# A transformer layer's row stage: the product for v moved between the weights' transposes and the values, v in four buffers

## The chip, the cores and the metric

The kernel runs on one core of one Trainium2 chip. The metric is the device time of one execution in microseconds (us). Durations of instructions are in us or, where marked, ns.

## What is computed

A MetaFormer layer on x of shape [8, 64, 64, 256]: attention along the rows and then along the columns of each image, plus a 5x5 depthwise convolution of v, and after it a feed-forward layer with 8 experts. Cut to what matters here:

```python
def conv_ref(x, ...):              # x normalised over its channels
    q = x @ Wq.T + bq
    k = (x @ Wk.T + bk) * scaling
    v = x @ Wv.T + bv
    lepe = depthwise_conv_5x5(v, Wlepe) + blepe
    qr, kr, vr = (t.reshape(B, H, W, 8, 32) for t in (q, k, v))
    attn_w = softmax(einsum('bhqnd,bhknd->bhnqk', qr, kr) + mask_w)
    v1 = einsum('bhnqk,bhknd->bhqnd', attn_w, vr)       # along the rows
    attn_h = softmax(einsum('bqwnd,bkwnd->bwnqk', qr, kr) + mask_h)
    out = einsum('bwnqk,bkwnd->bqwnd', attn_h, v1)      # along the columns
    return (out.reshape(B, H, W, C) + lepe) @ Wo.T + bo
...
x = x + conv_ref(layernorm(x)); t = x + ffn_of_the_chosen_expert(layernorm(x))
```

## The kernel before

The kernel has four stages. The **row stage** normalises x, makes q, k and v and computes v1, the attention along the rows; then come the convolution of v, the **column stage** with the output product and the routing, and the experts. Only the row stage is touched by the change.

The row stage runs 128 steps, 16 for each of 8 images. A step is four image rows, that is 256 tokens in two tiles of 128. The engines work on different steps at the same time, each by its own list (the function by_rows of each engine). TensorE in step s does scores(s), the transposes of the exponentials of step s-1 (weights_T), the transposes of x for step s+2, the values of step s-1, and the products for q, k and v of step s+2. Each product is 12 matmuls of fp32r: high and low parts of x and of the weights, three terms (the low part of x comes third). ScalarE (ACT) copies the transposed exponentials from PSUM (take_weights_T, L856), takes the high part of the transposed x (L872), moves q and k of step s+1 out of PSUM with their biases (L880, L885), and makes the 16 exponentials of step s (L849). VectorE (DVE) takes the statistics of x for step s+3 (L1068), adds the masks to the scores (L1035), takes the low part of x (L1150), the maxima (L1042), normalises the values of step s-1 (L1048, L1050), moves v of step s+1 out of PSUM with its bias (L1165) and centres x for step s+3 (L1076). In every second step it also splits a piece of the experts' weights (L1179, L1180). GpSimd (POOL) adds the bias of the output to x and computes the inverse deviations.

All loads and stores of this stage are issued by one queue, SP, in one order for each step: in odd steps the split weights and the next piece of them (L438, L439, L430 or L433); x for step s+4 (L455); x with its bias (L460, two); q and k of step s+1 (L466, L469); v1 of step s-1 (L475, two); v of step s+1 (L484, four).

On TensorE, ACT and DVE the first and last images are written out and the six between are a loop over images of 16 written-out steps; SP and POOL have no loop here. An engine's order is fixed by its list; between engines there are only semaphores. x_in, xn, r_q, r_k, v_st and v1_st have two buffers each; r_sc, r_ex, r_exT, xT_high and xT_low have one, and the transposed exponentials and the values share the PSUM tile ps_t.

## Time and profile before

| | us |
|---|---|
| median of 3 runs | 4749.78 (4748.46 to 4751.4) |
| the profiled execution | 4760.86 |
| its span, first to last instruction | 4759.1 |
| TensorE busy / DVE / ACT / POOL in the span | 4093.4 / 3188.1 / 2601.0 / 2171.5 |

A row of a table by stretches gives the us in which each engine was busy there. In a chain of waits each piece is the work that the end waited for; "issue" is time for which the profile shows no work. A timeline gives the start, the duration, the engine, the line (L642 is line 642 of the kernel), what is written and read, how many instructions are merged, and in brackets how long the engine stood before it and what released it. PE is TensorE, PEld its weight load, SPq the queue of SP's DMA issues.

### The profile page before, as it was taken

How to read it: one execution, taken by the hardware profiler on the slowest of the kernel's cores; microseconds unless marked ns; L12 is line 12 of the kernel's file. 1: busy time of each engine (PE TensorE's matmuls, PEld its weight loads, DVE VectorE, ACT ScalarE, POOL GpSimd, SP SyncE). 2: the span in 40 equal slices, each digit the busy share in tenths (PEclk: the TensorE clock that was granted, in tenths of full speed). 3: DMA queues.
4: the chain of work that ended last, by engine and by line, in shares of the span. 5: the costliest groups of instructions: out<-in, count | busy, mean ns of one | idle time of the engine just before them, and what ended most of it. 6: DMA issues, size and time to landing. Idle time of an engine off the chain costs nothing.

```text
span 4759.1 us, 140278 instructions
## 1 busy us (share of the span) xinstructions
PE 4093.4 (86%) x55380; PEld 3738.4 (79%) x55380; DVE 3188.1 (67%) x6028; ACT 2601.0 (55%) x6569; POOL 2171.5 (46%) x2266
## 2 busy tenths in 40 slices
PE   6989888989798868787778881899999999999996
PEld 6888877878787757677767781888888898988995
DVE  5777776777543346676667672677777777777775
ACT  4767666767632257666656670444444454544443
POOL 2222222222100035576657677356556565665665
PEclk9999999999899879998889895999999999999998
DMA  6777777777689986545655552032122313132000
GB/s 178 219 203 214 202 200 200 216 202 214 176 185 314 255 213 206 173 129 183 189 176 144 172 136 101 25 109 96 61 83 76 109 45 113 43 112 104 9 0 1
DMA packets 834068, 688.28 MB, mean 145 GB/s; under 512 B 385464, under 2 KB 790352, under 8 KB 825024
## 3 DMA queue, kind: packets, MB, share of 16 engines
q1 hardware_dynamic: 738656, 510.49, 37.7%
q0 software_dynamic: 60000, 127.81, 8.0%
q10 hardware_dynamic: 34816, 41.95, 3.6%
q8 instruction: 385, 6.31, 0.6%
q14 instruction: 211, 1.73, 0.1%
HBM read 637.40 MB, written 292.67 MB: 195 GB/s over the span
## 4 chain that ended last, share of the span: by engine, by line
PE 67%; issue 10%; DMA 9%; DVE 6%; POOL 5%; SPq 2%; ACT 1%; DVEq 0%; POOLq 0%; ACTq 0%
PE ps_t L826 12%; PE ps_s L809 12%; PE ps_p L685 8%; PE ps_s L618 5%; PE ps_t L630 5%; PE ps_t L642 5%; PE ps_p L692 4%; PE ps_p L751 4%; PE ps_p L719 3%; DMA tok_g<-slot_table,slots_of 3%; DMA gate_logits<-lg_st 2%; PE ps_p L650 2%; PE ps_s L719 2%; PE ps_t L719 2%; PE ps_p L764 1%
## 5 line engine op out<-in xcount | busy, mean ns | idle before, releaser
L826 PE MATMUL ps_t<-w2x,h_high 128*128 128x256 f32 x4544 | 846.6, 288 | 30.8 <-DVE h_low L1313 30.8
L826 PEld LDWEIGHTS ps_t<-w2x,h_high 128*128 128x128 f32 x4544 | 719.6, 194 | 43.3 <-DVE h_low L1313 36.9
L826 PE MATMUL ps_t<-w2x,h_low 128*128 128x256 f32 x2272 | 647.3, 285 | 0.0
L968 ACT ACTIVATE h_raw<-ps_s,w1x 128x512 f32<-128x512 f32 x568 | 392.1, 690 | 450.4 <-PE ps_s L809 434.3
L809 PE MATMUL ps_s<-fT_high,w1x 128*128 128x512 f32 x2272 | 618.6, 394 | 6.8 <-DMA w1x<-w_halves,weights_of 2.9
L1313 DVE TENSOR_TENSOR h_low<-h_raw,h_high 128x512 fp32r<-128x512 f32 x568 | 383.2, 687 | 337.6 <-ACT h_high L971 337.6
L849 ACT ACTIVATE r_ex<-r_sc,r_max 128x64 f32<-128x64 f32 x2048 | 504.3, 335 | 79.7 <-DVE r_max L1042 79.7
L849 ACT ACTIVATE c_ex<-c_sc,c_max 128x64 f32<-128x64 f32 x2048 | 501.7, 335 | 33.5 <-DVE c_max L1042 32.2
L809 PEld LDWEIGHTS ps_s<-fT_high,w1x 128*128 128x128 f32 x2272 | 422.5, 188 | 101.4 <-issue 8.4
L1506 POOL DMA_INDIRECT xg<-out,tok_g x300 | 316.4, 1055 | 404.6 <-DVE yo L1301 218.2
L1430 POOL TENSOR_TENSOR xb_st<-x_in,bo_sb 128x512 f32<-128x512 f32 x128 | 167.2, 1307 | 683.7 <-DMA x_in<-in_x 683.7
L826 PEld LDWEIGHTS ps_t<-w2x,h_low 128*128 128x128 f32 x2272 | 439.5, 193 | 0.0
L957 ACT ACTIVATE fT_high<-ps_p 128x512 fp32r<-128x512 f32 x144 | 78.4, 597 | 536.8 <-PE ps_p L791 536.8
L971 ACT ACTIVATE h_high<-h_raw 128x512 fp32r<-128x512 f32 x568 | 359.1, 632 | 18.0
L809 PE MATMUL ps_s<-fT_low,w1x 128*128 128x512 f32 x1136 | 356.1, 395 | 0.0
L1553 POOL DMA_INDIRECT out<-yo,tok_s x284 | 288.8, 1017 | 86.5 <-issue 86.5
L1460 POOL COPY c_q<-big 128x512 f32<-128x512 f32 x128 | 138.7, 1084 | 377.9 <-issue 376.3
L1415 POOL DMA_INDIRECT slot_table<-r_pair,r_slot_i x256 | 260.0, 1015 | 72.8 <-issue 70.2
L856 ACT ACTIVATE r_exT<-ps_t 128x1024 f32<-128x1024 f32 x128 | 131.1, 1024 | 265.0 <-PE ps_t L630 265.0
L751 PE MATMUL ps_p<-wo_sb,oT_sb 128*128 128x256 f32 x1024 | 261.2, 400 | 11.7 <-issue 11.2
L1406 POOL TENSOR_SCALAR veps<-mv 128x2 f32<-128x2 f32 x256 | 60.8, 237 | 439.5 <-DVE mv L1071 420.4
L809 PEld LDWEIGHTS ps_s<-fT_low,w1x 128*128 128x128 f32 x1136 | 213.7, 188 | 49.4
(188 smaller groups left out, 9467.6 us busy)
## 6 DMA issues: line engine op xcount, KB each, us to landing
band<-in_bands ACTq DMA_DIRECT2D x128, 320.0 KB, 5.8
v_rows<-v_st SPq DMA_DIRECT2D x256, 132.0 KB, 3.5
v_in<-v_rows SPq DMA_DIRECT2D x128, 264.0 KB
x_in<-in_x SPq DMA_DIRECT2D x128, 256.0 KB, 3.8
xb_rows<-xb_st SPq DMA_DIRECT2D x256, 128.0 KB, 3.5
q_cols<-r_q SPq DMA_DIRECT2D x128, 256.0 KB, 3.0
k_cols<-r_k SPq DMA_DIRECT2D x128, 256.0 KB, 3.6
lepe_rows<-big SPq DMA_DIRECT2D x64, 512.0 KB, 10.1
```

The costliest lines, as they stand in the source:

```text
L685: last = nc.tensor.matmul(ps_p[bank][:, ST * m:ST * m + ST], wt[part][:, c, P * m:P * m + P], x_[:, c, :], start=(k + m == 0), stop=(k == ...
L719: last = nc.tensor.matmul(bank[:, :, to], band[:, g % T_RING, ch % GROUP, P * (BLOCKS - 1 - blk):P * (BLOCKS - blk)], v_ch[:, :, of], star ...
L751: last = nc.tensor.matmul(ps_p[1][:, C * t:C * t + C], oT_sb[:, e, P * t:P * t + P], wo_sb[:, e, :], start=(e == 0), stop=(e == 1))
L809: last = nc.tensor.matmul(ps_s[:, f % 2, :], w1_hl[par][w_][:, c, P * f:P * f + P], x_[:, c, :], start=(k == 0), stop=(k == 3 * KC - 1))
L826: last = nc.tensor.matmul(ps_t[:, C * i:C * i + C], x_[:, f, rows], w2_hl[par][w_][:, f, :], start=(k == 0), stop=(k == 3 * FB - 1))
L849: last = nc.scalar.activation(ex[:, line, :], sc[:, line, :], ACT.Exp, bias=mx[:, line:line + 1])
L968: nc.scalar.activation(h_raw[:, f, :], ps_s[:, f % 2, :], ACT.Relu, bias=b1_sb[par][:, f:f + 1]).then_inc(relu_done, 1)
L971: nc.scalar.activation(h_high[:, f, :], h_raw[:, f, :], ACT.Copy).then_inc(h_high_done, 1)
L1313: nc.vector.tensor_tensor(h_low[:, f, :], h_raw[:, f, :], h_high[:, f, :].bitcast(F32), ALU.subtract).then_inc(h_low_done, 1)
L1415: nc.gpsimd.indirect_dma_start(out=slot_t, out_offset=bass.IndirectOffsetOnAxis(ap=r_slot_i[:, t:t + 1], axis=0), in_=r_pair[:, t, :], in_ ...
L1506: nc.gpsimd.indirect_dma_start(out=xg[n % RING][:, i, :], out_offset=None, in_=out_t, in_offset=bass.IndirectOffsetOnAxis(ap=tok_g[:, n % ...
L1553: nc.gpsimd.indirect_dma_start(out=out_t, out_offset=bass.IndirectOffsetOnAxis(ap=tok_s[:, par, i:i + 1], axis=0), in_=yo[par][:, i, :], i ...
```

## The change

TensorE's order in a step becomes: the transposes of x for step s+2, scores of step s, the transposes of the exponentials of step s-1, the product for v of step s+2, the values of step s-1, the products for q and k of step s+2. The wait for the low part of x moves from q's product to v's. ACT copies the transposed exponentials after q and k instead of ahead of everything. DVE takes the low part of x before the masked scores, moves v of step s+2 out of PSUM (before: of step s+1), and normalises the values after x is centred. ACT and DVE wait for k's product, now the last to read xT_high and xT_low, before they overwrite them. v_st has four buffers in place of two, with four semaphores for their stores, and v's bias add waits for the values of three steps back. SP issues the four stores of v ahead of the two of v1. The bias of the convolution, bl_sb, is no longer loaded at the start: it lies in memory that the row stage uses, and SP loads it when the row stage's stores have landed; DVE waits for it ahead of the convolution.

```diff
@@ class Step
+    def quad(self):
+        return self.s % 4
...
+    def lap(self):
+
+        return self.b * (STEPS // 4) + self.s // 4
...
-            bl_sb = sba("bl_sb", [P, C])
...
-                v_st = sbr("v_st", [P, 2, TT, 2, VCOLS, PARITY])
+                v_st = sbr("v_st", [P, 4, TT, 2, VCOLS, PARITY])
...
+                bl_sb = conv_only.enter_context(nc.sbuf_tensor("bl_sb", [P, C], F32))
...
-        v_stored = [sem(f"v_stored{n}") for n in range(2)]
+        v_stored = [sem(f"v_stored{n}") for n in range(4)]
...
-            for dst, src in ((bv_sb, bv), (bo_sb, bo), (gb_sb, gate_b), (bl_sb, blepe)):
+            for dst, src in ((bv_sb, bv), (bo_sb, bo), (gb_sb, gate_b)):
...
@@ -468,6 +477,14 @@
                     need(sp, k_done, q.index + 1)
                     sp.dma_start(k_t[:, :, cols].rearrange("c p n -> p c n"), r_k[:, q.par]
                                  ).then_inc(qk_stored[q.par], 16)
+                q = s.plus(1)
+                if q.valid:
+                    need(sp, v_done, q.index + 1)
+                    spots = bass.ds(q.index * TT, TT)
+                    for k in range(SLICES):
+                        to = big[:, k, spots, :] if k < 2 else v_t[k - 2, :, spots, :]
+                        sp.dma_start(to, v_st[:, q.quad, :, k // 2, KEY_DIM // 2 * (k % 2):KEY_DIM // 2 * (k % 2 + 1), :]
+                                     .rearrange("p t d n -> p t (d n)")).then_inc(v_stored[q.quad], 16)
                 q = s.plus(-1)
                 if q.valid:
                     need(sp, o_done, q.index + 1)
@@ -475,25 +492,20 @@
                         sp.dma_start(lines_by_column(v1_t, q)[:, :, PARITY * VCOLS * e:PARITY * VCOLS * (e + 1)],
                                      v1_st[64 * e:64 * e + 64, q.par].rearrange("p l d n -> p l (d n)")
                                      ).then_inc(v1_stored[q.par], 16)
-                q = s.plus(1)
-                if q.valid:
-                    need(sp, v_done, q.index + 1)
-                    spots = bass.ds(q.index * TT, TT)
-                    for k in range(SLICES):
-                        to = big[:, k, spots, :] if k < 2 else v_t[k - 2, :, spots, :]
-                        sp.dma_start(to, v_st[:, q.par, :, k // 2, KEY_DIM // 2 * (k % 2):KEY_DIM // 2 * (k % 2 + 1), :]
-                                     .rearrange("p t d n -> p t (d n)")).then_inc(v_stored[q.par], 16)
 
             straight_steps(4, 1, by_rows)
 
 
             sp.wait_ge(o_ready, LAST)
             sp.wait_ge(o_done, LAST)
+            for n in range(4):
+                sp.wait_ge(v_stored[n], 64 * (LAST // 4))
             for n in range(2):
-                sp.wait_ge(v_stored[n], 64 * (LAST // 2))
                 sp.wait_ge(v1_stored[n], 32 * (LAST // 2))
                 sp.wait_ge(qk_stored[n], 32 * (LAST // 2))
                 sp.wait_ge(xb_stored[n], 32 * (LAST // 2))
+            sp.dma_start(bl_sb[:, :], blepe.partition_broadcast(P)).then_inc(bl_load, 16)
+
...
@@ -652,47 +664,45 @@
                 return last
 
             def by_rows(s):
+                ahead, behind = s.plus(2), s.plus(-1)
+                if ahead.valid:
+                    need(pe, xn_ready, ahead.index + 1)
+                    need(pe, xnT_done, ahead.index)
+                    need(pe, xT_low_done, ahead.index)
+                    four_transposes(ps_p[0], xn[:, ahead.par]).then_inc(xT_ready, 1)
                 if s.valid:
                     need(pe, q_done, s.index + 1)
                     need(pe, k_done, s.index + 1)
                     scores(s.index, r_q[:, s.par], r_k[:, s.par])
-                q = s.plus(-1)
-                if q.valid:
-                    weights_T(q.index, r_ex)
-                q = s.plus(2)
-                if q.valid:
-                    need(pe, xn_ready, q.index + 1)
-                    need(pe, xnT_done, q.index)
-                    need(pe, xT_low_done, q.index)
-                    four_transposes(ps_p[0], xn[:, q.par]).then_inc(xT_ready, 1)
-                q = s.plus(-1)
-                if q.valid:
-                    need(pe, v_done, q.index + 1)
-                    values(q.index, r_exT, v_st[:, q.par])
-                q = s.plus(2)
-                if q.valid:
-                    need(pe, xnT_done, q.index + 1)
-
-                    terms = [(0, xT_high, c) for c in range(KC)] + [(1, xT_high, c) for c in range(KC)] + [
-                        (0, xT_low, c) for c in range(KC)]
+                if behind.valid:
+                    weights_T(behind.index, r_ex)
+
+                terms = [(0, xT_high, c) for c in range(KC)] + [(1, xT_high, c) for c in range(KC)] + [
+                    (0, xT_low, c) for c in range(KC)]
+                if ahead.valid:
+                    need(pe, xnT_done, ahead.index + 1)
+                    need(pe, v_done, ahead.index)
+                    for k, (part, x_, c) in enumerate(terms):
+                        if k == 2 * KC:
+                            need(pe, xT_low_done, ahead.index + 1)
+                            settle(pe)
+                        for t in range(TT):
+                            last = nc.tensor.matmul(ps_p[3][:, C * t:C * t + C], x_[:, c, P * t:P * t + P],
+                                                    wv_hl[part][:, c, :], start=(k + t == 0),
+                                                    stop=(k == 3 * KC - 1 and t == 1))
+                    last.then_inc(v_ready, 1)
+                if behind.valid:
+                    need(pe, v_done, behind.index + 1)
+                    values(behind.index, r_exT, v_st[:, behind.quad])
+                if ahead.valid:
                     for bank, wt, taken, ready in ((1, wq_hl, q_done, q_ready), (2, wk_hl, k_done, k_ready)):
-                        need(pe, taken, q.index)
+                        need(pe, taken, ahead.index)
                         for k, (part, x_, c) in enumerate(terms):
-                            if bank == 1 and k == 2 * KC:
-                                need(pe, xT_low_done, q.index + 1)
-                                settle(pe)
                             for m in range(KC):
                                 last = nc.tensor.matmul(ps_p[bank][:, ST * m:ST * m + ST],
                                                         wt[part][:, c, P * m:P * m + P], x_[:, c, :],
                                                         start=(k + m == 0), stop=(k == 3 * KC - 1 and m == 1))
                         last.then_inc(ready, 1)
-                    need(pe, v_done, q.index)
-                    for k, (part, x_, c) in enumerate(terms):
-                        for t in range(TT):
-                            last = nc.tensor.matmul(ps_p[3][:, C * t:C * t + C], x_[:, c, P * t:P * t + P],
-                                                    wv_hl[part][:, c, :], start=(k + t == 0),
-                                                    stop=(k == 3 * KC - 1 and t == 1))
-                    last.then_inc(v_ready, 1)
 
             looped_steps(pe, 2, 1, by_rows, settle)
...
@@ -862,13 +872,10 @@
                 nc.scalar.activation(rp[:, :, :], rl[:, :, :], ACT.Exp).then_inc(r_exp, 1)
 
             def by_rows(s):
-                q = s.plus(-1)
-                if q.valid:
-                    take_weights_T(q.index, r_exT)
                 q = s.plus(2)
                 if q.valid:
                     need(act, xT_ready, q.index + 1)
-                    need(act, v_ready, q.index)
+                    need(act, k_ready, q.index)
                     nc.scalar.activation(xT_high[:, :, :].rearrange("p c t -> p (c t)"), ps_p[0][:, :], ACT.Copy
                                          ).then_inc(xnT_done, 1)
                 q = s.plus(1)
@@ -885,13 +892,17 @@
                         last = nc.scalar.activation(r_k[:, q.par, c, :], ps_p[2][:, ST * c:ST * c + ST],
                                                     ACT.Identity, bias=bk_sb[:, c:c + 1], scale=SCALING)
                     last.then_inc(k_done, 1)
+                q = s.plus(-1)
+                if q.valid:
+                    take_weights_T(q.index, r_exT)
                 if s.valid:
                     exps(s.index, r_sc, r_ex, r_max)
...
@@ -1140,30 +1151,24 @@
                 if q.valid:
                     need(dve, x_load[q.par], 16 * (q.turn + 1))
                     stats(x_in[:, q.par], 0, TT, stat1)
-                if s.valid:
-                    masked(s.index, 0, r_sc)
                 q = s.plus(2)
                 if q.valid:
                     need(dve, xnT_done, q.index + 1)
-                    need(dve, v_ready, q.index)
+                    need(dve, k_ready, q.index)
                     settle(dve)
                     nc.vector.tensor_tensor(xT_low[:, :, :].rearrange("p c t -> p (c t)"), ps_p[0][:, :],
                                             xT_high[:, :, :].rearrange("p c t -> p (c t)").bitcast(F32),
                                             ALU.subtract).then_inc(xT_low_done, 1)
                 if s.valid:
+                    masked(s.index, 0, r_sc)
                     maxima(s.index, r_sc, r_max)
-                q = s.plus(-1)
-                if q.valid:
-                    need(dve, v1_stored[q.par], 32 * q.turn)
-                    normalised(q.index, r_rec, v1_st[:, q.par, :, 0:KEY_DIM, :].rearrange(
-                        "p (t r) d n -> p t r n d", r=2))
-                q = s.plus(1)
+                q = s.plus(2)
                 if q.valid:
                     need(dve, v_ready, q.index + 1)
-                    need(dve, v_stored[q.par], 64 * q.turn)
-                    need(dve, o_ready, q.index - 1)
+                    need(dve, v_stored[q.quad], 64 * q.lap)
+                    need(dve, o_ready, q.index - 3)
                     nc.vector.tensor_tensor(
-                        v_st[:, q.par, :, :, 0:KEY_DIM, :].rearrange("p t e d n -> p t e (d n)"),
+                        v_st[:, q.quad, :, :, 0:KEY_DIM, :].rearrange("p t e d n -> p t e (d n)"),
                         ps_p[3][:, :].rearrange("p (t e c) -> p t e c", t=TT, e=2),
                         bv_sb[:, :].rearrange("p (e c) -> p e c", e=2).unsqueeze(1).broadcast_to([P, TT, 2, P]),
                         ALU.add).then_inc(v_done, 1)
@@ -1172,6 +1177,11 @@
                     need(dve, rstd1, q.index + 1)
                     need(dve, xT_ready, q.index - 1)
                     centred(xn[:, q.par], x_in[:, q.par], 0, TT, xn_ready)
+                q = s.plus(-1)
+                if q.valid:
+                    need(dve, v1_stored[q.par], 32 * q.turn)
+                    normalised(q.index, r_rec, v1_st[:, q.par, :, 0:KEY_DIM, :].rearrange(
+                        "p (t r) d n -> p t r n d", r=2))
                 if s.valid and s.s % 2 == 0:
                     need(dve, w_load, 16 * s.turn + 16)
                     need(dve, w_stored, 32 * s.turn)
@@ -1183,6 +1193,7 @@
...
+            dve.wait_ge(bl_load, 16)
```

The waits for v_stored at the end of the row stage on the other engines are widened to four in the same way.

## Rows read from the trace of the kernel before

**Rows 1.** Stretches: us, busy us of each engine (instructions), granted clock, DMA share, GB/s.

```profile
60.00:200.00 140.00, 128.31 (x2687) 118.87 (x2688) 105.23 (x211) 105.06 (x336) 34.47 (x45) 1.00 0.75 212
```

**Rows 2.** Chain of waits over one step: start us, us, what.

```profile
847.74 1.09 PE ps_s L618 x64
848.83 1.02 PE ps_t L630 x8
849.85 0.44 PE ps_p L650 x4
850.29 0.72 issue
851.01 1.22 PE ps_t L642 x64
...
855.39 1.63 PE ps_p L692 x12
857.01 1.09 PE ps_s L618 x64
```

**Rows 3.** Timeline, DVE and ACT in the same step: start us, us, work.

```profile
847.61 0.75 DVE L1068 BATCH_NORM_STATS2 stat<-x_in 128x6 f32<-128x256 f32 x2
...
849.00 1.23 DVE L1035 TENSOR_TENSOR r_sc<-ps_s,masks 128x1024 f32<-128x1024 f32 x1 [0.36 <-PE ps_s L618]
...
849.89 1.02 ACT L856 ACTIVATE r_exT<-ps_t 128x1024 f32<-128x1024 f32 x1 [1.76 <-PE ps_t L630]
...
850.81 0.59 ACT L872 ACTIVATE xT_high<-ps_p 128x512 fp32r<-128x512 f32 x1
...
851.29 0.84 ACT L880 ACTIVATE r_q<-ps_p,bq_sb 128x256 f32<-128x256 f32 x2
...
851.64 0.69 DVE L1150 TENSOR_TENSOR xT_low<-ps_p,xT_high 128x512 fp32r<-128x512 f32 x1 [1.42 <-ACT xT_high L872]
...
852.25 1.21 DVE L1042 TENSOR_REDUCE r_max<-r_sc 128x16 f32<-128x1024 f32 x1
...
853.49 3.94 ACT L849 ACTIVATE r_ex<-r_sc,r_max 128x64 f32<-128x64 f32 x16 [0.63 <-DVE r_max L1042]
```

**Rows 4.** Groups by line, TensorE, 40 to 1280 us: work | busy, mean | idle before.

```profile
L642 PE MATMUL ps_t<-v_st,r_exT 64*64 64x33 f32 x8192 | 157.3, 240 | 93.2 <-issue 93.2
```

**Rows 5.** The chain of waits where TensorE's loop jumps back.

```profile
809.97 4.18 issue
...
815.28 3.13 issue
```

**Rows 6.** Timeline of SP's issues, parts: start us, us, line, transfer.

```profile
74.69 0.40 SPq L455 DMA_DIRECT2D x_in<-in_x  x1
...
114.03 0.45 SPq L455 DMA_DIRECT2D x_in<-in_x  x1
...
212.55 0.41 SPq L455 DMA_DIRECT2D x_in<-in_x  x1
...
709.38 1.38 SPq L438 DMA_DIRECT2D w_halves<-w_high  x1
```

**Rows 7.** DMA, 60:200 us (packets, MB, share), then 709.0:709.5 us (tenths in 40 slices).

```profile
q8 instruction: 21, 0.34, 1.3%
...
DMA  9766653320100900000000000001345579899588
...
q8 instruction: 1, 0.02, 12.0%
```

**Rows 8.** The loads of x (L455), 60 to 1260 us.

```profile
DMA to landing us min/median/max: 2.8/3.8/6.1
```

**Rows 9.** SP's waits, 60 to 1260 us: in total, times, longest.

```profile
SPq L475 <- DVE v_st L1050: 58.9, 63, 1.9
```

**Rows 10.** Timeline at the two ends of the row stage, in brackets idle before.

```profile
47.18 0.71 PE L685 MATMUL ps_p<-xT_high,wq_high 128*128 128x256 f32 x4 [1.51 <-ACT r_q L880]
...
1291.48 1.03 DVE L1190 TENSOR_TENSOR big<-ps_s,bl_sb 128x512 f32<-128x512 f32 x1 [15.10 <-PE ps_s L719]
```

More of the change, by code:

```diff
@@ L58, in par @@
         return self.s % 2
+    @property
+    def quad(self):
+        return self.s % 4
+    @property
+    def lap(self):
+        return self.b * (STEPS // 4) + self.s // 4
     @property
@@ L316, in metaformer_kernel @@
         o_ready, o_done = sem("o_ready"), sem("o_done")
-        band_blank = sem("band_blank")
+        band_blank, bl_load = sem("band_blank"), sem("bl_load")
         band_load = [sem(f"band_load{n}") for n in range(T_RING)]
@@ L355, in metaformer_kernel @@
             sem(n) for n in ("fT_ready", "fT_done", "h_ready", "relu_done", "f_ready", "y_taken", "yo_ready"))
-        CONST_DMAS = 5 + 2 + 4 + 8
+        CONST_DMAS = 5 + 2 + 3 + 8
         LOGITS_BACK, SHIFT, EXPS, PROBS, EXPERTS, COUNTS, SUMS = 6, 7, 8, 9, 10, 11, 12
@@ L702, in _ @@
             pe.wait_ge(band_blank, 2)
-            for n in range(2):
-                pe.wait_ge(v_stored[n], 64 * (LAST // 2))
+            for n in range(4):
+                pe.wait_ge(v_stored[n], 64 * (LAST // 4))
             for ch in range(C):
@@ L891, in _ @@
             looped_steps(act, 2, 1, by_rows, settle)
+            for n in range(4):
+                act.wait_ge(v_stored[n], 64 * (LAST // 4))
             for n in range(2):
-                act.wait_ge(v_stored[n], 64 * (LAST // 2))
                 act.wait_ge(v1_stored[n], 32 * (LAST // 2))
@@ L1441, in _ @@
                 pool.wait_ge(qk_stored[n], 32 * (LAST // 2))
-                pool.wait_ge(v_stored[n], 64 * (LAST // 2))
                 pool.wait_ge(v1_stored[n], 32 * (LAST // 2))
+            for n in range(4):
+                pool.wait_ge(v_stored[n], 64 * (LAST // 4))
             nc.gpsimd.memset(band[0:64, :, :, KERN * 64:BLOCKS * P], 0.0).then_inc(band_blank, 1)
```

## The prediction

> **What bounds the kernel now.** I read the stretches first (which stage the edit touches and how full its engines are), then the chain of waits over one step, then the timelines of ScalarE (ACT), VectorE (DVE) and the issuing queue SP. The edit lies in the row stage, 128 steps between about 44 and 1276 us. There TensorE is busy 128.3 of 140 us at full granted clock, and the DMA engines 0.75 of the time [rows 1]. The chain over one step [rows 2] is TensorE alone: scores 1.09 us, weights' transposes 1.02, the transposes of x 0.44, a gap of 0.72, values 1.22, q and k 3.16 (with 0.05 before them), v 1.63; the next scores start 857.01 - 847.74 = 9.27 us later. The gap is the one thing in it that is no work. The values wait there for ACT's copy of the transposed weights, which starts 0.04 us after the transposes end and takes 1.02 [rows 3]; only the 0.44 us of x's transposes cover it. Over the stage the gap is 93.2 us [rows 4], 93.2 / 128 = 0.73 a step. Where TensorE's loop over an image jumps back it stands 4.18 + 3.13 us [rows 5]; I count 5 such places, of one pattern.
>
> A second engine is nearly as full, and the page's table of busy time does not show it: SP issues every load and store of this stage in one order. Between the loads of x issued at 74.69 and 212.55 lie 15 steps [rows 6], so 137.86 / 15 = 9.19 us a step, in which SP stood still for 0.36 us in all by the gaps between its issues. So issuing costs SP 9.2 us a step when it never waits, against 9.27 for TensorE.
>
> **The change, part by part.**
>
> TensorE's new order is transposes of x, scores, weights' transposes, v, values, q and k. The same instructions stay: 0.44 + 1.09 + 1.02 + 1.63 + 1.22 + 3.16 = 8.56 us [rows 2]. Removing the gap is worth 0.72 a step at most.
>
> Is the cover enough? I lay the new order out from the start of x's transposes, with the durations of [rows 2, 3]. ACT takes x's high part at 0.48 (the next instruction follows 0.48 later, as 850.81 to 851.29), then copies q and k (0.84 for the two of q, 1.4 in all as they overlap), then the weights from 2.6, when their transposes have ended (0.44 + 1.09 + 1.02), to 3.6; 0.1 later the values may start (851.01 against 849.89 + 1.02). TensorE has the v product until 4.2. So 0.5 us are to spare, and the new wait costs nothing as long as ACT is free at 0.48. DVE takes the low part from 1.4 to 2.1; v needs it for its last third at 3.6. The masked scores then end at 3.2, the maxima at 4.4, the exponentials run until 8.3, and x's next transposes end at 8.56 + 0.44: ACT's and DVE's circle is 7.8 us long and fits. The new waits for k in place of v (ACT and DVE before they overwrite x's transposed copy) are met when the step begins. Behind v's bias on DVE wait the centred x and the normalised values; they end at about 7.4 and are next needed at 8.56 (x) and 10.1 (the transposes into the same bank). v written two steps ahead needs the four buffers and no new wait. A missed cover would cost up to the 0.72 that was gained.
>
> SP's order: the four stores of v go ahead of the two of the attention's lines. v is now done a step early, so the stores start at once; the stores behind them wait for the normalised values at 7.4, about where they stood. Nothing is taken off the queue, so its 9.2 us of issue a step stays, and it becomes the longest chain. Is that price fixed? SP's issues are mostly short, but some are stretched: the load of x at 74.69 takes 0.40, the store of weights at 709.38, as many bytes, 1.38 [rows 6]. In the half microsecond from 709.0 an instruction packet is loaded, and the sixteen DMA engines stand empty for about half of it [rows 7]. So it is the issue that is held up, not the transfers. There are 21 large instruction packets in 15 steps [rows 7], about 1.4 a step, a number that follows the program and not the time; where SP waits anyway a stretch is hidden, so SP looks cheaper in later images. Bounds for a step on SP that never waits: the four steps from 74.69 to 114.03 give 39.34 / 4 = 9.83 [rows 6], and if every stretch were hidden TensorE's 8.56 decides. I take the 15 steps, 9.19, the longest run without waits.
>
> The Trainium skill (Perfetto Trace Analysis, "What "DMA-bound" means") names an issuing sequencer that is solid with DMA slices as one of the ways to be bound, apart from the transfers themselves; the run of 15 steps agrees. By that rule the sum is the one below.
>
> How far may SP fall behind? It loads x four steps ahead. In the new order it does so at about 0.2 in even steps and at 1.9 in odd ones, behind the weights' issues. The load lands 3.8 us later [rows 8], the statistics take 1.0 (0.75 [rows 3] and their aggregate), and x's low part, masked scores and maxima behind them on DVE. If x is issued at 6.5, DVE takes the low part at 2.8 of the next step, ends it at 3.5, and the weights' copy on ACT ends a step later just when v does. Beyond that TensorE stands. So SP may lag 6.5 - 1.9 = 4.6 us. It loses 9.19 - 8.56 = 0.63 a step and reaches that after 7 steps; from there a step is 9.19. Each of the 5 jumps gives SP over 7.3 us to catch up [rows 5], so the lead of 4.6 is had in 6 runs (two images, four of one, two). Gain: 6 x 4.6 + 128 x (9.27 - 9.19) = 27.6 + 10.2 = 38 us. That SP did wait for the normalised values in 63 steps, 58.9 us [rows 9], is the slack this lead uses up.
>
> Ends of the stage: in the first steps two gaps of 1.51 ahead of q go [rows 10], less some 0.8 before v: 2 us. In the last steps ACT copies q and k while it waits for the transposes: 1.4 us (the copies' length). The bias of the convolution, now loaded when the rows end, is first used at 1291.48, after DVE stood for 15.1 us [rows 10]; some 4 of these pass until the last stores have landed, and the rest covers a load of 128 KB where one of 256 KB takes 3.8, at most 6.1 [rows 8]. Without cover it would cost those 4 to 6 us once. The larger fill of v's buffers stands beside the loads of the constants. Sum: 38 + 2 + 1.4 = 42 us.
>
> **The rivals.**
>
> A, the forecast: SP's issue takes TensorE's place. The profiled execution took 4760.9 and the median is 4749.8, 0.2% below; I subtract from the median: 4708 us.
>
> B, TensorE stays the bound: the gap goes in all steps but the last three, 125 x 0.73 = 91 us, less a little that two waits more may cost, 4660. It needs stretches that stay hidden, or a lag that hurts nobody. For it: in half of all steps SP had time to wait for the normalised values [rows 9], so it is not always at 9.2. Against it: where it waits, a stretch falls into the wait, and the wait is what the shorter step takes away. The Trainium skill (DMA: Bandwidth & Descriptors, "Issuing engines are not separate DMA queues") holds the time to issue a DMA to be usually small beside the transfer; by that B would come, and the trace differs here.
>
> C, SP is dearer than 9.19, since it now never rests. Each 0.1 us of pace is 12.8 us over the stage. From 9.43 the gain is under 0.2%; from 9.58 it is a loss of that size; at the 9.83 of the worst four steps, 128 x 0.56 - 27.6 - 3.4 = 41 us slower, 4790. At 9.47 it is 4744.
>
> D, slower, by a new wait: the copy of the weights on ACT now stands behind x's high part and the copies of q and k. If the exponentials of the step before hold ACT up, the values wait for it. The place is the values on TensorE; it decides when ACT is free later than 0.5 + 0.7 us behind my layout, that is if the circle of ACT and DVE is over 9.3 and not 7.8. At 1.35 us late in every step it costs 0.15 x 128 = 19 us, 4769. Against it: ACT is busy 105 of 140 us and DVE the same [rows 1].
>
> **How the numbers follow.** A 0.54, B 0.21, C 0.16, D 0.09. The predicted time is A's, 4708. The range reaches from B's 4660 to 4743, the upper part of A and half of C, and leaves out D, the rest of C and the cases better than B. About 0.2% (9.5 us) is what a measurement can tell from no change. Faster: A, B and a little of C, 0.77; within: most of C, 0.13; slower: D and the end of C, 0.10. A alone would be 4690 to 4728.
>
> **What the changed profile would show.** The gap ahead of the values nearly gone just behind a jump, with steps of 8.6 us, and steps near 9.2 some seven steps later. SP without waits between its issues from there on. DVE's statistics idle for the loads of x for far more than before, and TensorE's idle time moved to v's last third or to the values. In B the steps are 8.6 throughout; in D TensorE idles ahead of the values with ACT as the releaser in every step, also just behind a jump. I am wrong if SP idles and steps are still over 9, or if SP's issue per step falls under 8.6.

## The result, and the profile after

The changed kernel takes 4694.64 us (median of 4 runs, 4679.34 to 4698.65) against 4749.12 for the kernel before; the ratio is 0.9879, 95% interval 0.9854 to 0.9903. So the gain is some 54 us where 42 were forecast, and the time is 13 us below the 4708 on record. The profiled execution has a span of 4696.3 us.

First the stretch of [rows 1], in the kernel after. TensorE is busy 131.19 of 140 us (before 128.31), the DMA engines 0.77 (before 0.75): it moved, but not to the 140 that a TensorE without waits would show.

```profile
60.00:200.00 140.00, 131.19 (x2802) 122.69 (x2801) 109.93 (x219) 108.19 (x345) 34.15 (x46) 1.00 0.77 218
```

The chain of waits shows two kinds of steps. This is one a little behind a jump of TensorE's loop, in the columns of [rows 2]. No issue gap is left in it, and the next transposes of x start 665.54 - 657.36 = 8.18 us later. Against 9.27 before that is 1.09 less, while the gap was only 0.72. (L662 is x's transposes, L630 the scores, L642 the weights' transposes, L690 v, L654 the values, L702 q and k.)

```profile
657.36 0.44 PE ps_p L662 x4
657.80 1.09 PE ps_s L630 x64
658.89 1.02 PE ps_t L642 x8
659.91 1.42 PE ps_p L690 x12
661.34 1.14 PE ps_t L654 x63
662.48 3.06 PE ps_p L702 x24
665.54 0.44 PE ps_p L662 x4
```

Some steps later the chain leaves TensorE. From 835.11 to 908.07 it is SP's issues and nothing else but some 0.05 us between them, 73 us long; then it is a load of x (3.81), its statistics on DVE, the low part of x, and the last third of v's product. Then TensorE has the chain until the loop jumps back (2.72 and 3.34 us, where [rows 5] had 4.18 and 3.13).

```profile
834.37 0.66 DVE xn L1087 x2
835.11 0.58 SPq L469
835.74 0.64 SPq L469
836.41 1.52 SPq L475
...
906.07 1.53 SPq L448
907.64 0.43 SPq L442
908.08 0.05 issue
908.18 3.81 DMA x_in<-in_x
912.00 0.76 DVE stat L1079 x2
...
913.13 0.70 DVE xT_low L1159
913.83 0.14 issue
913.96 0.71 PE ps_p L690 x4
...
927.38 2.72 issue
...
931.28 3.34 issue
```

Both kinds have their part: of the chain from 60 to 1100 us 400 us are SP's issues, 84 loads of x and 394 TensorE's work; in the kernel before 897 are TensorE's and none SP's.

TensorE pays for a late x twice. Here it stands 2.60 us ahead of v's last third, and then the values take 1.93 us where they take 1.2 elsewhere (timeline); between 606 and 615 us the granted clock is 0.62 in the mean, so TensorE is at the lower of its two levels (1.2 GHz) for most of it.

```profile
607.78 1.20 PE L690 MATMUL ps_p<-wv_high,xT_low 128*128 128x256 f32 x4 [2.60 <-DVE xT_low L1159]
608.90 1.93 PE L654 MATMUL ps_t<-v_st,r_exT 64*64 64x33 f32 x64
```

```profile
606.00:615.00 9.00, 7.22 (x90) 6.96 (x91) 6.39 (x14) 3.93 (x16) 2.05 (x3) 0.62 0.81 227
```

Between the first and the last scores the clock falls 15 times, ten of them away from the loop's jumps, for 93 us in all; in the kernel before it was five times, all at the jumps, for 38 us.

TensorE's groups by line over 40 to 1240 us (work, busy, mean, then idle before and what ended it) show the move for the whole stage. Ahead of the values (L654) TensorE stood 93.2 us in [rows 4], now 8.4. It now stands ahead of v (L690), 47.7 us, nearly all of it until DVE has the low part of x.

```profile
L654 PE MATMUL ps_t<-v_st,r_exT 64*64 64x33 f32 x8192 | 161.2, 243 | 8.4 <-issue 8.4
...
L690 PE MATMUL ps_p<-wv_high,xT_low 128*128 128x256 f32 x508 | 86.7, 294 | 47.7 <-DVE xT_low L1159 47.2
```

Who waits for what between 60 and 1200 us (total, times, longest), first in the kernel before, then after. DVE's statistics now wait 171.2 us for x, four times as long.

```profile
DVE stat L1068 <- DMA x_in<-in_x: 43.7, 41, 2.8
```

```profile
DVE stat L1079 <- DMA x_in<-in_x: 171.2, 62, 6.1
```

The loads themselves hardly got slower: the landing times, in the columns of [rows 8], are 4.0 in the median where they were 3.8. So x is late because it is issued late.

```profile
DMA to landing us min/median/max: 2.9/4.0/7.1
```

SP's own waits between 60 and 1200 us in the kernel after. The wait for the normalised values, 58.9 us in 63 places in [rows 9], is 10.0 in 7; all its waits together come to 20.4.

```profile
SPq L492 <- DVE v_st L1061: 10.0, 7, 3.3
SPq L464 <- DVE xn L1087: 6.3, 14, 1.0
SPq L486 <- DVE v_st L1170: 2.4, 6, 0.7
SPq L475 <- ACT r_q L887: 1.4, 2, 1.2
SPq L478 <- ACT r_k L892: 0.3, 1, 0.3
```

The length of the row stage is read from the starts of the first and the last matmul of the scores (line, work, count: duration in ns least/median/most, first and last start). Before it was 1260.5 - 43.9 = 1216.6 us, after 1212.2 - 44.6 = 1167.6, so 49.0 us of the gain are in this stage. This line is shown for all the kernels below.

```profile
L618 PE MATMUL ps_s<-r_k,r_q x8192: 217/217/364, 43.9 to 1260.5; 32*64 32x64 f32 x200
```

```profile
L630 PE MATMUL ps_s<-r_k,r_q x8192: 211/217/365, 44.6 to 1212.2; 32*64 32x64 f32 x200
```

### The profile page after: what moved, and what is told of

The parts are those of the page before. It is cut to its first block, busy times and chain, and to the rows that moved or that the text cites. A ratio compares the mean times of both kernels' runs of the same rounds, so it can differ in the third digit from the quotient of the medians.

```text
span 4696.3 us, 140281 instructions
## 1 busy us (share of the span) xinstructions
PE 4097.5 (87%) x55380; PEld 3760.9 (80%) x55380; DVE 3199.8 (68%) x6028; ACT 2600.0 (55%) x6569; POOL 2176.7 (46%) x2266
## 4 chain that ended last, share of the span: by engine, by line
PE 55%; SPq 12%; DMA 11%; issue 9%; DVE 7%; POOL 5%; ACT 1%; DVEq 0%; POOLq 0%; ACTq 0%
PE ps_t L836 12%; PE ps_s L819 12%; PE ps_p L761 4%; SPq L486 4%; PE ps_s L630 4%; PE ps_t L642 3%; PE ps_p L729 3%; PE ps_p L702 3%; DMA tok_g<-slot_table,slots_of 3%; PE ps_t L654 3%; DMA gate_logits<-lg_st 3%; DMA x_in<-in_x 2%; PE ps_p L690 2%; PE ps_s L729 2%; SPq L492 2%
## 5 line engine op out<-in xcount | busy, mean ns | idle before, releaser
L1426 POOL DMA_INDIRECT slot_table<-r_pair,r_slot_i x256 | 259.9, 1015 | 72.4 <-issue 69.7
L930 ACT ACTIVATE v_run<-big 128x2048 f32<-128x2048 f32 x32 | 119.6, 3739 | 240.9 <-issue 193.8
L1480 POOL TENSOR_TENSOR o<-o,lepe_in 128x512 f32<-128x512 f32 x128 | 162.4, 1269 | 188.9 <-DMA lepe_in<-lepe_rows 146.2
```

The source lines that it names most:

```text
L1426: nc.gpsimd.indirect_dma_start(out=slot_t, out_offset=bass.IndirectOffsetOnAxis(ap=r_slot_i[:, t:t + 1], axis=0), in_=r_pair[:, t, :], in_ ...
```

## The experiments

**Theory A**: the number of SP's issues sets the row stage now, and TensorE set it before. **The rival** in most of the runs: the traffic on the DMA engines, or the latency of x, sets it. In the expectations "six jumps" is a miscount: there are five in which two steps grow to some 13 us. They put SP's work at 9.15 us a step in the changed kernel, 8.39 in e1 and 8.24 in e10; by the rule of the table below it is 9.09, 8.14 and 8.08.

### Take two issues off SP: e1_xb_pool and e2_before_xb_pool

The two stores of x with its bias go from SP to POOL, the bytes stay; in the changed kernel and in the kernel before.

```diff
@@ SP, by_rows
-                q = s.plus(3)
-                if q.valid:
-                    need(sp, xb_ready, q.index + 1)
-                    for h2 in range(2):
-                        sp.dma_start(by_column(xb_t, q, h2), xb_st[64 * h2:64 * h2 + 64, q.par]
-                                     ).then_inc(xb_stored[q.par], 16)
@@ POOL, by_rows
                     inverse_deviation(0, TT, stat1, q.index, 1e-6, eps1, rstd1)
+                    pool.wait_ge(xb_ready, q.index + 1)
+                    for h2 in range(2):
+                        pool.dma_start(by_column(xb_t, q, h2), xb_st[64 * h2:64 * h2 + 64, q.par]
+                                       ).then_inc(xb_stored[q.par], 16)
```

> The changed kernel, with the two stores of xb issued by POOL behind its own statistics instead of by SP; the bytes moved and the order on TensorE stay. In the changed kernel SP is idle 12.9 us in 121 steps of the row stage, so a step is SP's own work, 9.15 us; the two stores of xb are two of its some thirteen issues, about 0.65 us each. Theory A (the row stage is bound by the number of issues that SP makes): SP needs about 7.8 us a step, TensorE becomes the bound again at the 8.20 us that it shows in the steps behind a loop's jump, and the first convolution comes some 110 us earlier: about 4590 us. Rival (the bound is the traffic itself, DMA engines busy 0.77 to 0.78): the bytes are the same, so 4690 to 4700 us. A third way (POOL's issues cost it more than it has to spare, or come late for the next step's xb): slower than 4695.

> The kernel before with the same move of the two stores of xb from SP to POOL. Theory A: before, TensorE's order set the step (9.27 us) and SP had about 105 us to spare in the stage, so SP's relief gives nothing but a few us behind the jumps of the loop: 4735 to 4752 us. Rival (SP's issues bounded the kernel before too, and the order on TensorE gave its gain in another way): 4640 us or less. If POOL is harmed by the issues, it shows here as a time above 4760.

Measured: e1 4662.03 us, ratio 0.9791 (0.9757 to 0.9824) beside 0.9879 for the changed kernel; e2 4762.72, ratio 1.0008 (0.9990 to 1.0026). The ends of the row stage, e1 and then e2:

```profile
L624 PE MATMUL ps_s<-r_k,r_q x8192: 211/217/365, 44.8 to 1182.3; 32*64 32x64 f32 x200
```

```profile
L612 PE MATMUL ps_s<-r_k,r_q x8192: 211/217/365, 45.4 to 1268.2; 32*64 32x64 f32 x200
```

The stage is 1137.5 us in e1, 30 less than after, and 1222.8 in e2, none less than before. So SP's relief is worth something only under the new order, as A says, and with the same bytes, against the rival. But the size was wrong: 110 us were expected, and by the ratios it is 42. SP's work fell to 8.14 us a step (the table below) and not to 7.8; part of that is that its other issues grew longer: between 400 and 700 us the stores of v into big take 0.94 us in the median, against 0.64 in the changed kernel, with the DMA engines at 0.82 against 0.77. And the jumps, which SP's queue had absorbed, cost time again: e9 below, the same kernel without them, is 38 us shorter in this stage.

### Put one issue more on SP: e5_x_split and e6_before_x_split

```diff
-                    sp.dma_start(x_in[:, q.par], token_rows(x_t, q)).then_inc(x_load[q.par], 16)
+                    for t in range(TT):
+                        sp.dma_start(x_in[:, q.par, t], token_rows(x_t, q)[:, t]).then_inc(x_load[q.par], 16)
...
-                    need(dve, x_load[q.par], 16 * (q.turn + 1))
+                    need(dve, x_load[q.par], 32 * (q.turn + 1))
```

(POOL's wait in the same way.)

> The changed kernel, with every load of x in two issues of half the bytes (the same bytes, one more issue a step on SP). Theory A (SP's issues bound the row stage): 128 more issues at 0.4 to 0.65 us each, less the 13 us that SP is idle: 35 to 70 us more, 4730 to 4765 us. Rival (the DMA engines' traffic bounds it): nothing beyond a few us, 4690 to 4702 us.

> The kernel before with every load of x in two issues. Theory A: SP has about 105 us to spare in the stage of the kernel before (0.8 us a step), which takes most of 128 issues at 0.4 to 0.65 us: within 15 us of the kernel before, 4745 to 4765 us. Rival (an issue costs the same in both kernels, so SP is as near the bound before as after): 35 to 70 us more, 4785 to 4820 us.

Measured: e5 4756.78 us, ratio 1.0012 (0.9992 to 1.0031): the one issue more took the whole gain back. e6 4759.51, ratio 1.0006 (0.9992 to 1.0021): the kernel before doesn't feel it. The row stage of e5:

```profile
L631 PE MATMUL ps_s<-r_k,r_q x8192: 217/217/364, 43.5 to 1253.6; 32*64 32x64 f32 x200
```

That is 1210.1 us, 42.5 more than after, or 0.33 us for each of 128 issues. This execution is the fastest of its ten; by the ratios the whole kernel lost 63 us, 0.49 for each. In e6 SP's waits fell from 101.3 us to 27.6, so there the issues went into time that SP had to spare. The two pairs together show which engine sets the pace in which kernel.

### Is it x's latency, or the order on SP: e3_x_first and e4_old_sp_order

In e3 the load of x stands ahead of the weights' issues in odd steps; in e4 v1's two stores stand ahead of v's four, as before. The edit of e3 (that of e4 exchanges two blocks likewise):

```diff
-                if s.valid and s.s % 2 == 1:
-                    sp.wait_ge(w_split, s.turn + 1)
-                    store_weights(s.turn)
-                    if s.turn + 1 < LAST // 2:
-                        load_weights(s.turn + 1)
                 q = s.plus(4)
                 if q.valid:
...
                     sp.dma_start(x_in[:, q.par], token_rows(x_t, q)).then_inc(x_load[q.par], 16)
+                if s.valid and s.s % 2 == 1:
+                    sp.wait_ge(w_split, s.turn + 1)
+                    store_weights(s.turn)
+                    if s.turn + 1 < LAST // 2:
+                        load_weights(s.turn + 1)
```

> The changed kernel, with SP's load of x ahead of the three issues for the weights in the odd steps; the number of issues stays. Theory A (it is the sum of SP's issues that sets the step, and DVE's waits for x are only where its lateness shows): the loads of x come 1.5 us earlier in every second step, but the pace stays at SP's 9.15 us: 4685 to 4702 us. Rival (the latency of x sets the pace: DVE waits 134 us in 48 places for x between 200 and 1150 us): half of these waits become 1.5 us shorter, 30 us or more off: 4665 us or less.

> The changed kernel with SP's stores in the order of the kernel before (v1's two ahead of v's four). Theory A: the same issues in another order, so the same sum: within 10 us of the changed kernel, 4685 to 4710 us. Rival (the order of the stores is a part of the gain: DVE's division of the values now stands last in its step, and SP, held by it ahead of v's stores, starts the next load of x later): 4715 us or more.

Measured: e3 4700.99 us, ratio 0.9895 (0.9872 to 0.9918); e4 4697.1, ratio 0.9888 (0.9864 to 0.9912). Neither differs from the changed kernel's 0.9879. In e3 the statistics' waits for x between 200 and 1150 us went from 134 us in 48 places to 153 in 83: each shorter, but more of them. With this queue as the bound, an earlier place in it for x gained nothing that can be measured. Nor is the diff's new order of the stores on SP a part of the gain that shows.

### Take the jumps away: e7_straight and e8_before_straight

```diff
-            looped_steps(pe, 2, 1, by_rows, settle)
+            settle(pe)
+            straight_steps(2, 1, by_rows)
```

(ACT and DVE in the same way.)

> The changed kernel, with the row stage's steps on TensorE, ACT and DVE written out instead of looped, so that no engine jumps back (SP and POOL have it so already). In the changed kernel each of the six jumps makes two steps of some 13 us out of 8.2. Theory A (the jumps are absorbed: SP goes on issuing in them, and the stage is SP's 9.15 us a step all the same): the gain is at most the 13 us in which SP is idle, 4680 to 4698 us. Rival (a jump is paid in full, six times 8 to 9 us): 4640 to 4650 us.

> The kernel before, with the steps of its row stage written out on TensorE, ACT and DVE. There TensorE's order sets the step at 9.23 to 9.30 us, and each of the six jumps stands in TensorE's starts as two steps of 13.2 and 13.3 us, 7.9 us over the others: theory A: the jumps were paid in full there, 45 to 50 us off, so 4700 to 4710 us, about the time of the changed kernel, because SP's 9.15 us lie just below. Rival (SP's work bounds the kernel before as it does the changed one, or written-out code costs as much as the jumps): 4740 us or more.

Measured: e7 4678.79 us, ratio 0.9859 (0.9834 to 0.9884); e8 4689.65, ratio 0.9878 (0.9856 to 0.9900). The ends of the row stage, e7 and then e8:

```profile
L630 PE MATMUL ps_s<-r_k,r_q x8192: 211/217/266, 43.1 to 1185.8; 32*64 32x64 f32 x200
```

```profile
L618 PE MATMUL ps_s<-r_k,r_q x8192: 217/217/266, 42.1 to 1208.8; 32*64 32x64 f32 x200
```

Without its jumps the kernel **before** has a stage of 1166.7 us, 49.9 less: the length of the changed kernel's (1167.6), to a microsecond. All but one of its full steps are 9.21 to 9.24 us, the issue gap ahead of the values still there (93.9 us in all). Of the 49.9 some 41 are the ten long steps at the jumps; the rest is in the other steps, which take 9.30 in the looped images. In the changed kernel the same edit gives 24.9 us of stage in the profiled execution, which is the fastest of its four, and some 10 us by the ratios, whose intervals overlap. The four runs lie between 4659 and 4690 us, the slower the lower their mean granted clock (0.941 to 0.934). In the profiled one SP waits hardly less (18.4 us for 20.4); its work is shorter, 8.92 us a step for 9.09, which is 21 of the 24.9. So A held for e8. For e7 the ratios say A, the profiled execution lies between A's 13 us and the rival's 40 to 50, and its 24.9 does not show that a part of each jump was paid. What the change earned is, for the larger part, jumps that SP's queue covers, and only to a smaller part shorter steps.

### Both reliefs: e9, e10, e11 and e12

e9 has e7's and e1's edits, e11 the same two in the kernel before. In e10 it is ACT that issues the stores, one step later, ahead of the exponentials. e12 is e10 with the weights' issues of every second step moved to POOL.

```diff
@@ e10, ACT, by_rows
+                q = s.plus(2)
+                if q.valid:
+                    need(act, xb_ready, q.index + 1)
+                    for h2 in range(2):
+                        act.dma_start(by_column(xb_t, q, h2), xb_st[64 * h2:64 * h2 + 64, q.par]
+                                      ).then_inc(xb_stored[q.par], 16)
                 if s.valid:
                     exps(s.index, r_sc, r_ex, r_max)
@@ e12, POOL, by_rows
+                if s.valid and s.s % 2 == 1:
+                    pool.wait_ge(w_split, s.turn + 1)
+                    store_weights(s.turn)
+                    if s.turn + 1 < LAST // 2:
+                        load_weights(s.turn + 1)
```

> The changed kernel with both reliefs: steps written out (as in e7_straight) and xb stored by POOL (as in e1_xb_pool). With xb on POOL alone the mean step was 8.97 us, of which some 54 us of the stage, 0.43 us a step, are the jumps; SP's work was 8.39 us. Theory A (what is left without jumps is the later of SP's 8.4 and TensorE's 8.2 us): 8.4 to 8.6 us a step, 4600 to 4625 us. Rival (the jumps were absorbed there as well, because DMA engines busy 0.83 to 0.86 make SP's issues longer): 4645 to 4662 us.

> The changed kernel with steps written out and xb stored by ACT, one step later, ahead of the exponentials, where ACT waits about 2 us a step for DVE's maxima. Theory A: SP is relieved as with POOL, ACT gives 1.3 us a step out of its waiting time, the packets stay on a hardware queue: 4600 to 4630 us. Rival (ACT becomes late with the exponentials and xT_high, or the traffic bounds): 4650 us or more.

> The kernel before with both reliefs, the control of e9_straight_xb_pool: the same issues and no jumps, but the old order on TensorE. Theory A (with SP relieved and no jumps, what is left is TensorE's order, 9.23 us a step, as in e8_before_straight): 4680 to 4700 us, and the distance to e9_straight_xb_pool, 70 to 90 us, is what the order is worth when nothing else bounds. Rival (the old order gained from SP's relief too): 4670 us or less.

> The kernel of e10_straight_xb_act (steps written out, xb stored by ACT), with the three issues for the weights of every second step on POOL instead of SP. There SP's work was 8.24 us a step, of which these issues are some 0.75, and TensorE's mean step 8.60 us against the 8.20 that it shows when nothing is late. Theory A (SP's work, just above TensorE's 8.20, still makes the loads of x late): SP needs some 7.5 us, the step comes to 8.2 to 8.35 us, 30 to 50 us off: 4570 to 4590 us. Rival (what makes x late now is the traffic, DMA engines busy at 0.85 and more, or POOL's issues cost it or the engines more): 4605 us or more.

Measured: e9 4616.58 us, ratio 0.9710 (0.9683 to 0.9738); e10 4618.19, ratio 0.9719 (0.9684 to 0.9753); e11 4696.42, ratio 0.9882 (0.9853 to 0.9911); e12 4605.57, ratio 0.9692 (0.9661 to 0.9723). The row stage of e9, of e11 and of e12:

```profile
L624 PE MATMUL ps_s<-r_k,r_q x8192: 211/217/364, 43.2 to 1142.3; 32*64 32x64 f32 x200
```

```profile
L612 PE MATMUL ps_s<-r_k,r_q x8192: 217/217/266, 43.5 to 1214.3; 32*64 32x64 f32 x200
```

```profile
L617 PE MATMUL ps_s<-r_k,r_q x8192: 211/217/363, 41.7 to 1125.9; 32*64 32x64 f32 x200
```

e9 and e11 differ by the change alone: 1099.1 against 1170.8 us, 72 us. That is the worth of TensorE's new order where SP has more room and nothing jumps, against the 49 that it shows as it was made. e11 is no faster than e8: the old order gains nothing from SP's relief.

e12 is a miss by 15 us of A's 4590, and its 4605.57 lies at the rival's 4605. But x is not what is late, as the rival had it: DVE's waits for x between 200 and 1050 us are down to 3.1 us, SP works 7.18 us a step, and yet a step is 1084.2 / 127 = 8.54 us and not 8.2 to 8.35. Between 400 and 700 us the DMA engines are at 0.84 there. What is left is in TensorE itself: of the chain from 60 to 1100 us its work is 95%, and 2.6% (27 us) is "issue". Here it stops inside a run of four matmuls of one operand pair (timeline, in the columns of [rows 10]):

```profile
224.13 0.40 PE L689 MATMUL ps_p<-xT_high,wq_low 128*128 128x256 f32 x2
226.70 0.40 PE L689 MATMUL ps_p<-xT_high,wq_low 128*128 128x256 f32 x2 [2.17 <-issue]
226.94 0.72 PE L689 MATMUL ps_p<-xT_low,wq_high 128*128 128x256 f32 x4
227.46 1.06 PE L689 MATMUL ps_p<-xT_high,wk_high 128*128 128x256 f32 x4
```

The stretches around it, in the columns of [rows 1]: in the stop the DMA engines are full (1.05), and behind it the granted clock is 0.57 in the mean, so TensorE is at the lower of its two levels (1.2 GHz) for most of it, and four matmuls take 1.06 us in place of 0.64.

```profile
224.00:227.00 3.00, 0.83 (x8) 0.74 (x7) 1.90 (x7) 2.80 (x12) 0.00 (x0) 1.00 1.05 334
227.00:231.00 4.00, 4.00 (x25) 3.76 (x28) 0.00 (x0) 0.00 (x0) 2.20 (x3) 0.57 0.69 170
```

So with SP out of the way the limit is again TensorE, with stops of its own. This one falls where the DMA engines are full, but others fall where they are not (0.33 in a stop of 1.84 us at 191 us, 0.59 and 0.53 in two shorter ones at 348 and 434). The packets' own times in the traces say more. In the row stages of e9, e10 and e12 TensorE has 18 stops of 1.5 us or longer with "issue" ahead of its next work, and in 17 of them an instruction packet is moving; of the 67 stops from 0.3 to 1.3 us that holds for one. Such packets move for 17 to 18% of the time. So the long stops go with the loading of instructions and the short ones do not; what the short ones are, and whether traffic makes either longer, wasn't tried. e9, e10 and e12 beat both kernels; their intervals overlap, so none of them is shown to be the best.

All the kernels in one table, each by its one profiled execution but for the ratio. The stage is the difference of the two starts. SP's waits are the sum of its list between the first and the last load of x after 60 us, and its work is the rest of that stretch over its steps (in the kernel after 62.5 to 1182.8 us, 122 loads: (1120.3 - 20.4) / 121):

| kernel | ratio | row stage, us | SP waits, us | SP's work a step, us |
|---|---|---|---|---|
| before | 1 | 1216.6 | 101.3 | 8.82 |
| before, two issues less on SP (e2) | 1.0008 | 1222.8 | 306.9 | 7.17 |
| before, one more (e6) | 1.0006 | 1223.3 | 27.6 | 9.50 |
| before, no jumps (e8) | 0.9878 | 1166.7 | 72.4 | 8.65 |
| before, no jumps, two less (e11) | 0.9882 | 1170.8 | 243.0 | 7.26 |
| after | 0.9879 | 1167.6 | 20.4 | 9.09 |
| after, one more (e5) | 1.0012 | 1210.1 | 25.6 | 9.41 |
| after, two less (e1) | 0.9791 | 1137.5 | 104.6 | 8.14 |
| after, no jumps (e7) | 0.9859 | 1142.7 | 18.4 | 8.92 |
| after, no jumps, two less (e9) | 0.9710 | 1099.1 | 65.9 | 8.15 |
| after, no jumps, two on ACT (e10) | 0.9719 | 1091.5 | 67.8 | 8.08 |
| e10 with the weights on POOL (e12) | 0.9692 | 1084.2 | 164.4 | 7.18 |
| after, x first (e3) | 0.9895 | 1164.7 | 36.1 | 8.96 |
| after, old order on SP (e4) | 0.9888 | 1169.2 | 38.6 | 8.96 |

The order on TensorE is worth 49 us of this stage as it was made, 24 without jumps (e8 to e7), 85 with SP relieved (e2 to e1) and 72 with both (e11 to e9). By the ratios of the whole kernel it is some 57, 9, 103 and 82 us; the second of these is not clear of noise.

## Why the prediction was right, point by point

**SP takes TensorE's place.** It did, by the route that was written down: x late, DVE's low part late, TensorE standing ahead of v's last third. The chain from 835.11 to 913.96 is that sentence in rows, e5 and e1 show it by adding and taking issues, and e6 and e2 show that it is not so before. What the prediction had otherwise is the shape: steps near 9.2 from the seventh behind a jump on. Of the 123 steps between 55 and 1200 us 81 take at most 8.7 us, 23 take up to 11 and 19 more than 11; some 9.2 is their mean and hardly ever a step. The longest ones hold the lower clock behind a stop, which the prediction does not speak of. With SP waiting only 20.4 us in all, little of the stage can hang on that clock, but no run takes it away.

**The price of SP's step, 9.19 us.** Held. SP's pace after is 1120.3 / 121 = 9.26 us a step, and 9.09 without its waits. That rules out C, which needed 9.43 or more. The Trainium skill (Perfetto Trace Analysis, "What "DMA-bound" means") names a sequencer whose track is solid with DMA slices as one way to be bound; the 73 us of SP's issues in one chain agree with it. That SP looks cheaper where it waits held too: 8.82 in the kernel before, with the same issues. So did the reading of the stretched issues, see the last section.

**TensorE's own step, 8.56.** Mis-sized: it is 8.18 to 8.21 where nothing is late. The sum took the pieces of the chain of the kernel before, and some of them held small stops themselves. In the chain after, v takes 1.42 where it took 1.63, the values 1.14 where they took 1.22, and q and k 3.06 for 3.16, 0.39 in all. For v the waits show a reason: between 60 and 1200 us the loading of its weights stood for DVE's taking of the last v, 14.5 us in 73 places before and in none after. For the other two the reason isn't shown. So B would have given 128 x 1.07 = 137 us and not 91. It cost the forecast little, because SP was the bound.

**Pace and lead, 38 us together.** The mechanism was right, the size too small: the stage fell by 49.0. How the 11 us more divide between the two terms can't be told exactly. With SP's work at 9.09 the pace alone would be worth 128 x 0.18 = 23 us in place of 10.2, which covers them, and the lead would be about its 27.6; a dearer step leaves more to the lead. e8 gives the measure for it: the jumps and what hangs on them were worth 49.9 us in the kernel before, and the changed kernel is as short without taking them out.

**The ends.** At the start the two stops of 1.51 us are gone and one of 0.69 has come, but the 2 us are not to be seen at the first scores, which come 0.7 us later: x's transposes now stand ahead of them, and TensorE's first products run slowly for longer (1.05 us for four matmuls until some 37 us, before until 35; why isn't shown). The second stop lay behind the first scores, and the first step is 6.55 us in place of 7.73. From the last scores to the first matmul of the convolution it is 24.8 us for 25.8, so 1.0 of the 1.4 came; and the bias of the convolution costs nothing: DVE's first use of it is at 1242.42, after a wait for TensorE, with its load issued at 1229.24.

**The new waits, rival D.** ACT has the weights' copy done in time: TensorE's values stand 8.4 us in the whole stage, 0.07 a step. D is out.

**Where the rest of the gain is.** The profiled executions differ by 62.8 us, 49 of them in the row stage and nearly all the rest in the stages behind it, which the change doesn't touch. From the first matmul of the convolution to the end, the profiled executions of all these kernels take 3446 to 3476 us (before 3472.8, after 3459.3), those without jumps in the row stage 3446 to 3454. Why is open; so a part of the ratios above can come from behind the row stage. The medians differ by 54.5.

A rule of the Trainium skill that spoke for B (DMA: Bandwidth & Descriptors, "Issuing engines are not separate DMA queues") holds that issuing from several engines saves only the sequencer's time, usually small beside the transfer. Here it is not small: from e7 to e10, with two issues a step moved to ACT, the row stage went from 1142.7 to 1091.5 us. Its other half, that all of them end in the same engines, agrees with v's stores, which take longer to issue at 0.82 than at 0.77 (0.94 us for 0.64).

## What to carry to other kernels

Count the issuing queue's time per step as an engine's time, and measure it in a stretch where it never waits: when the busiest engine and the queue are within a few per cent, shortening the engine's step buys slack and not time. A change that earns less than its gap is best asked twice, once with the next bound lifted in both kernels: here the same reorder is worth 24 us of the stage beside a full queue (9 by the ratios) and 72 beside a relieved one (82), once the loop's stalls are out of both. And a gain can be a stall that something else now covers: taking the stall out of the old kernel gave the same time.

## What the runs showed of the hardware

The jumps of a loop of 16 written-out steps cost the kernel before about 8 us each: the two steps at a jump take 12.4 to 14.6 us in place of 9.3, five times, and e8 has no such step. In all ten stops of TensorE at these jumps an instruction packet is moving, while such packets move for 18% of the stage. The Trainium skill (Runtime: NRT & Kernel Launch, "Instruction fetch mechanics") says that a taken branch out of the fetched window must wait for the target to be loaded; e8 and the packets agree with that, but no run separates the packet from what else a jump does.

SP's stretched issues are, in the changed kernel, what the prediction took them for. Between 400 and 700 us 39 of SP's 400 issues take over 0.4 us longer than the median of their kind. In 38 of them an instruction packet is moving, against 44 of the other 361, and the issue ends some 0.4 us behind the packet (0.17 to 0.59). The 39 take 37.5 us more than their medians, 1.15 us a step; an estimate from that is that SP would need 7.9 us a step without them, less than TensorE's 8.2. In e12, with the DMA engines at 0.84, it is 32 of 58, and the others are mostly v's stores. So there is a second cause there, and how the two share SP's time in the relieved kernels stays open.
